# Attention over a long context: when its projection groups run, and where the weights are prepared

### What does this kernel compute?

```python
def cross_attention(x, cond, mask):          # x 128 x 512, cond 12544 x 512
    q = w8a8_linear(x, wq, bq)               # rows and weights rounded to 8-bit steps
    k = cond @ wk.T + bk                     # 16 heads of 32
    v = cond @ wv.T + bv
    scores = q @ k.T * inv_sqrt_d + mask     # per head
    o = softmax(scores) @ v
    return w8a8_linear(o, wo, bo)            # wo quantised by rows, too
```

### What does the change do?

- The order of the groups is now a list (`GROUPS`), in which the second and third chunk of a block are interleaved: key groups 2 and 3 of the second chunk come after the first two of the third.
- 9 groups run ahead of the first score, 20 in block 0, 24 in each of blocks 1 to 6, 17 in block 7 (3, 3, 2, 2, 2, 2, 2, 1 in its steps), 8 in block 8 (2, 2, 1, 1, 1, 1, 0, 0).
- The key ring has 13 pieces instead of 17; the 8 KiB that come free hold the turned output weights and their scales. The output weights are loaded in the first block, quantised on VectorE and turned on TensorE in its steps 1 to 6, through the PSUM bank of the rescaling factors.
- The key weights are loaded, split and waited for by head group; two of their four low parts go from GpSimd to VectorE. The query weights are loaded after the value weights. High parts of the value weights are made between the first evictions.
- VectorE transposes the four heads of a unit in one instruction instead of four.
- Contexts and masks are loaded block by block in one order; the weights of the later layers are loaded after the first two experts instead of before them.

```diff
-K_PIECES = 17
+K_PIECES = 13
 PROB_SLOTS = 3
 COLUMNS = UNITS * HEADS
...
-ALL_GROUPS = groups_before(NB)
-def part_at(c, m):
-    if c in [chunks_of(s)[-1] for s in range(BLOCKS)]:
-        return (0, 1, 4, 5, 6, 7, 2, 3)[m]
-    return m
-def group(n):
-    c, m = (0, n) if n < 6 else ((n - 6) // 8 + 1, (n - 6) % 8)
-    return c, part_at(c, m)
-def group_of(c, k):
-    return groups_before(c) + [part_at(c, m) for m in range(parts_of(c))].index(k)
+GROUPS = [(0, k) for k in range(6)] + [(1, k) for k in (0, 1, 4, 5, 6, 7, 2, 3)]
+for _s in range(1, BLOCKS - 1):
+    _a, _b, _c = chunks_of(_s)
+    GROUPS += [(_a, k) for k in range(8)] + [(_b, k) for k in (0, 1, 4, 5, 6, 7)] + [(_c, k) for k in (0, 1)]\
+        + [(_b, 2), (_b, 3)] + [(_c, k) for k in (4, 5, 6, 7, 2, 3)]
+_a, _b = chunks_of(BLOCKS - 1)
+GROUPS += [(_a, k) for k in (0, 1, 4, 5, 6, 7)] + [(_b, k) for k in (0, 1, 4, 5, 6, 7)]\
+    + [(_a, 2), (_b, 2), (_a, 3), (_b, 3)]
+PLACE = {g: n for n, g in enumerate(GROUPS)}
+ALL_GROUPS = len(GROUPS)
+def first_group(c):
+    return PLACE[(c, 0)]
+def groups_through(c):
+    return max(PLACE[(c, k)] for k in range(parts_of(c))) + 1
+def groups_for_keys(s, g):
+    return max(PLACE[(c, g)] for c in chunks_of(s)) + 1
+def groups_for_values(s):
+    return max(PLACE[(c, k)] for c in chunks_of(s) for k in range(G, parts_of(c))) + 1
 def groups_at(p):
...
     s, q = p // PAIRS, p % PAIRS
     if s == 0:
-        return 8 + 3 * q
+        return 9 + (5 * q + 1) // 2
     if s < BLOCKS - 2:
-        return 32 + 24 * (s - 1) + 3 * q
-    return 176 + 2 * q if s == BLOCKS - 2 else min(ALL_GROUPS, 192 + 3 * q)
+        return 29 + 24 * (s - 1) + 3 * q
+    if s == BLOCKS - 2:
+        return 173 + (0, 3, 6, 8, 10, 12, 14, 16)[q]
+    return 190 + (0, 2, 4, 5, 6, 7, 8, 8)[q]
...
-            by_head = wq.rearrange("(d r) c n -> r d c n", r=HG)
-            for r in range(HG):
-                sp.dma_start(wq_nat[D * r:D * (r + 1), :, :], by_head[r]).then_inc(wq_landed, 16)
+            for g in range(G):
+                sp.dma_start(wk_nat[:, :, g * P:(g + 1) * P], wkT[:, :, g * P:(g + 1) * P]).then_inc(wk_landed[g], 16)
...
             sp.dma_start(ident[:, :], eye).then_inc(const_landed, 16)
-            sp.dma_start(wv_nat[:, :, :], wvT).then_inc(wv_landed, 16)
             for dst, src in ((bq_c, bq), (bk_c, bk)):
                 for r in range(HG):
                     sp.dma_start(dst[D * r:D * (r + 1), :], src.rearrange("(d r) g -> r d g", r=HG)[r])\
                       .then_inc(bias_landed, 16)
+            sp.dma_start(wv_nat[:, :, :], wvT).then_inc(wv_landed, 16)
+            by_head = wq.rearrange("(d r) c n -> r d c n", r=HG)
+            for r in range(HG):
+                sp.dma_start(wq_nat[D * r:D * (r + 1), :, :], by_head[r]).then_inc(wq_landed, 16)
             load_ctx(1)
             for t in range(NT):
                 load_mask(0, t)
             for i in range(NI):
                 sp.dma_start(sel[Q * i:Q * (i + 1), :, :], eye[0:Q, 0:Q].unsqueeze(1).to_broadcast([Q, NI, Q]))\
                   .then_inc(sel_landed, 16)
-            for s in range(BLOCKS):
-                begin, end = groups_at(PAIRS * s) if s else 0, groups_at(PAIRS * (s + 1))
-                late = groups_at(PAIRS * s + PAIRS - 1)
-                for c in range(2, NB):
-                    if begin <= groups_before(c - 1) < late:
-                        load_ctx(c)
-                if s + 1 < BLOCKS:
-                    for t in range(NT):
-                        if t == 2:
-                            for c in range(2, NB):
-                                if late <= groups_before(c - 1) < end:
-                                    load_ctx(c)
-                        load_mask(s + 1, t)
-                if s == BLOCKS - 2:
-                    sp.wait_ge(projected, ALL_GROUPS)
-                    sp.dma_start(wo_nat[:, :, :], wo).then_inc(wo_landed, 16)
-                    for where, what in ((bv_b, bv), (bo_b, bo), (bkg2_b, g_bkg2), (bg_b, g_bg), (ids_sb, expert_ids)):
-                        sp.dma_start(where[:, :], what.partition_broadcast(P)).then_inc(tail_landed, 16)
-                    for where, what in ((w_kg1[:, :, :], g_wkg1), (w_kg2[:, :], g_wkg2), (upper_sb[:, :], upper),
-                                        (gate_sb[:, :, :], gateT)):
-                        sp.dma_start(where, what).then_inc(tail_landed, 16)
-                    for where, what in ((w_gv, g_wv), (w_gg, g_wg), (w_go, g_wo), (w_gq, g_wq), (w_gk, g_wk)):
-                        sp.dma_start(where[:, :, :], what.rearrange("(c p) n -> p c n", p=P)).then_inc(gla_landed, 16)
+            sp.dma_start(wo_nat[:, :, :], wo).then_inc(wo_landed, 16)
+            for s in range(1, BLOCKS):
+                for c in chunks_of(s):
+                    load_ctx(c)
+                for tile in range(NT):
+                    load_mask(s, tile)
             def load_expert(e):
                 held = experts_at[e % EXPERT_SLOTS]
             sp.wait_ge(applied, PAIRS * (BLOCKS - 1))
             for e in range(2):
                 load_expert(e)
+            sp.wait_ge(projected, ALL_GROUPS)
+            for where, what in ((bv_b, bv), (bo_b, bo), (bkg2_b, g_bkg2), (bg_b, g_bg), (ids_sb, expert_ids)):
+                sp.dma_start(where[:, :], what.partition_broadcast(P)).then_inc(tail_landed, 16)
+            for where, what in ((w_kg1[:, :, :], g_wkg1), (w_kg2[:, :], g_wkg2), (upper_sb[:, :], upper),
+                                (gate_sb[:, :, :], gateT)):
+                sp.dma_start(where, what).then_inc(tail_landed, 16)
+            for where, what in ((w_gv, g_wv), (w_gg, g_wg), (w_go, g_wo), (w_gq, g_wq), (w_gk, g_wk)):
+                sp.dma_start(where[:, :, :], what.rearrange("(c p) n -> p c n", p=P)).then_inc(gla_landed, 16)
             sp.wait_ge(scored, HEADS * ALL_UNITS)
             for e in range(2, 4):
...
                         tr = nc.tensor.transpose(view[:, to:to + P], w_q[:, k, c * P:(c + 1) * P], ident_bf[:, :])
                 return tr
-            pe.wait_ge(w_hi_ready, CC)
+            for n in range(4):
+                pe.wait_ge(w_hi_ready, n + 1)
+                pe.wait_ge(wk_lo_ready[n], 1)
+                project(n, 0)
+                project(n, 1)
+            pe.wait_ge(w_hi_ready, 2 * CC)
             pe.wait_ge(w_lo_ready, CC)
-            for n in range(4):
+            for n in range(4, 6):
                 project(n, 0)
                 project(n, 1)
             pe.wait_ge(ident_ready, 1)
             for c in range(CC):
                 nc.tensor.transpose(xqT_ps[:, c * T:(c + 1) * T], xq[:, c * P:(c + 1) * P], ident_bf[:, :])
             nc.tensor.transpose(bank["t1"][:, 0:T], x_scale_w[:, :], ident[:, :]).then_inc(quant_turned, 1)
-            pe.wait_ge(w_hi_ready, 2 * CC)
-            pe.wait_ge(w_lo_ready, 2 * CC)
-            for n in range(4, 6):
-                project(n, 0)
-                project(n, 1)
+            project(6, 0)
+            project(6, 1)
             pe.wait_ge(quant_ready, 2)
             turn_weight(wq_q, ("s0", "s1"), range(CC)).then_inc(quant_turned, 1)
-            for n in range(6, 8):
-                project(n, 0)
-                project(n, 1)
+            project(7, 0)
+            project(7, 1)
             pe.wait_ge(turned_kept, 2)
             for g in range(G):
                 for c in range(CC):
                     mm = nc.tensor.matmul(bank["t0"][:, g * T:(g + 1) * T], wqT[:, c, g * P:(g + 1) * P],
                                           xqT[:, c, :], start=(c == 0), stop=(c == CC - 1))
             mm.then_inc(q_made, 1)
+            project(8, 0)
+            project(8, 1)
             pe.wait_ge(q_ready, 1)
             for p in range(ALL_PAIRS):
                     apply(p - 2)
                 if p == WO_STEP + 3:
                     pe.wait_ge(wo_scale_ready, 1)
+                    for k in range(CC):
+                        tr = nc.tensor.transpose(bank["a"][:, k * P:(k + 1) * P], wo_scale_w[:, k, :], ident[:, :])
+                    tr.then_inc(wo_scale_turned, 1)
+                if p == WO_STEP + 4:
+                    pe.wait_ge(wo_scale_kept, 1)
                     pe.wait_ge(wo_ready, 1)
-                    pe.wait_ge(kept, ALL_GROUPS)
-                    for k in range(CC):
-                        tr = nc.tensor.transpose(bank["k"][:, k * P:(k + 1) * P], wo_scale_w[:, k, :], ident[:, :])
-                    tr.then_inc(wo_scale_turned, 1)
-                    turn_weight(wo_q, ("v",), (0, 1)).then_inc(wo_turned, 1)
+                    turn_weight(wo_q, ("a",), (0, 1)).then_inc(wo_turned, 1)
+                if p == WO_STEP + 5:
+                    pe.wait_ge(wo_kept, 1)
+                    turn_weight(wo_q, ("a",), (2, 3)).then_inc(wo_turned, 1)
                 for n in todo[1:]:
                     project(n, 0)
                     project(n, 1)
-            pe.wait_ge(wo_scale_kept, 1)
```

(165 more changed lines are left out.)

7 lines of the change are left out of this document (1 added, 6 removed), and 16 rows, old and new, of the table RING.

### Where does the old version spend its time?

One profiled execution on the slowest core, in us unless ns is written; L12 is line 12 of the kernel. 1 busy time (PEld: TensorE's weight loads), 2 busy tenths in 40 slices (PEclk: granted clock), 3 DMA queues, 4 the chain that ended last, 5 costly groups with the idle time before them and its releaser, 6 DMA issues.

```text
span 1021.2 us, 36673 instructions
## 1 busy us (share of the span) xinstructions
PE 950.4 (93%) x15617; PEld 684.2 (67%) x15619; DVE 774.8 (76%) x2442; ACT 584.1 (57%) x1556; POOL 202.6 (20%) x129
## 2 busy tenths in 40 slices
PE   2999999999999999999999999999999885588998
PEld 2777776777677667777777777767666653354886
DVE  6455558777887778777888887778799879845995
ACT  4155536665565556656666665666467554513874
POOL 6122102221122111211112211222011000001597
PEclk9899999999999999999999999999999996679999
DMA  8110221012112111301131022111210138350491
GB/s 215 43 44 2 59 60 43 28 34 60 43 44 58 19 43 43 73 5 44 43 75 44 3 55 64 43 41 20 59 44 4 23 96 280 125 187 1 156 354 56
DMA packets 83715, 69.75 MB, mean 68 GB/s; under 512 B 55376, under 2 KB 73696, under 8 KB 79968
## 3 DMA queue, kind: packets, MB, share of 16 engines
q1 hardware_dynamic: 83552, 67.42, 22.4%
HBM read 67.14 MB, written 0.26 MB: 66 GB/s over the span
## 4 chain that ended last, share of the span: by engine, by line
PE 79%; DVE 8%; POOL 5%; issue 3%; ACT 3%; DMA 1%; SPq 1%; POOLq 0%; DVEq 0%; ACTq 0%
PE bank_k L461 14%; PE bank_v L461 14%; PE bank_k L456 12%; PE bank_v L456 12%; PE bank_o L521 9%; PE bank_s L488 8%; POOL expert_lo L917 4%; DVE prob L968 2%; PE bank_s L705 2%; PE bank_t L488 1%; PE bank_a L499 1%; ACT prob L780 1%; DMA raw<-in_ctx_rest 1%; PE bank_t L480 1%; POOL c_lo L893 1%
## 5 line engine op out<-in xcount | busy, mean ns | idle before, releaser
L780 ACT ACTIVATE prob<-prob,neg_max 128x384 f32<-128x384 f32 (+2 forms) x576 | 330.1, 576 | 258.0 <-DVE neg_max L996 258.0
L968 DVE CUSTOM_DVE_ANT_0 prob<-bank_s,mask_sb,neg_max 128x384 f32<-128x384 f32 (+2 forms) x288 | 153.9, 572 | 169.2 <-PE bank_t L488 78.1
L980 DVE STREAM_TRANSPOSE probT<-prob 128x384 f32<-128x384 f32 (+2 forms) x576 | 260.4, 511 | 2.2
L893 POOL TENSOR_TENSOR c_lo<-raw,c_hi 128x512 fp32r<-128x512 f32 (+1 forms) x100 | 128.6, 1289 | 651.4 <-ACT c_hi L744 651.4
L968 DVE CUSTOM_DVE_ANT_0 prob<-bank_t,mask_sb,neg_max 128x384 f32<-128x384 f32 (+2 forms) x288 | 155.6, 579 | 0.0
L488 PE MATMUL bank_s<-k_ring,q_sb 32*32 32x384 f32 (+1 forms) x2048 | 114.6, 494 | 17.5 <-DVE nm_raw L968 17.4
L521 PEld LDWEIGHTS bank_o<-probT,v_ring 128*32 128x32 f32 x6272 | 96.6, 114 | 45.8 <-DVE probT L980 34.5
L488 PE MATMUL bank_t<-k_ring,q_sb 32*32 32x384 f32 (+1 forms) x2048 | 117.4, 494 | 0.0
L521 PE MATMUL bank_o<-probT,v_ring 128*32 128x64 f32 x6272 | 109.1, 226 | 4.1 <-issue 4.1
L780 ACT ACTIVATION_READ_ACCUMULATOR prob<-prob,neg_max 128x1 f32 x576 | 109.2, 190 | 0.0
L456 PE MATMUL bank_k<-c_hi,wk_hi 128*128 128x512 f32 (+1 forms) x200 | 81.8, 409 | 25.1 <-POOL wk_lo L900 17.7
(11 more groups left out here) (233 smaller groups left out, 1465.3 us busy)
## 6 DMA issues: line engine op xcount, KB each, us to landing
raw<-in_ctx_rest SPq DMA_DIRECT2D x24, 1024.0 KB, 5.0
expert<-in_wg SPq DMA_DIRECT2D x16, 512.0 KB, 5.2
expert<-in_wu SPq DMA_DIRECT2D x16, 512.0 KB, 6.3
expert<-in_wd SPq DMA_DIRECT2D x16, 512.0 KB, 7.4
mask_sb<-in_mask SPq DMA_DIRECT2D x112, 48.0 KB, 2.8
wk_nat<-in_wkT SPq DMA_DIRECT2D x1, 1024.0 KB, 8.5
wq_nat<-in_wq SPq DMA_DIRECT2D x4, 256.0 KB, 9.0
wv_nat<-in_wvT SPq DMA_DIRECT2D x1, 1024.0 KB, 12.2
```

The costliest lines, as they stand in the source:

```text
L780: nc.scalar.activation(held, held, ACT.Exp, bias=neg_max[s % 2][:, n:n + 1], scale=-1.0, accum_out=row_sum[s % 2][:, n:n + 1]).then_inc(pr ...
L893: nc.gpsimd.tensor_tensor(c_lo[c % 2][:, cc, 0:w], raw[c % 2][:, cc, 0:w], c_hi[c % 2][:, cc, 0:w].bitcast(F32), ALU.subtract)\
L968: nc.vector.tensor_tensor_reduce(out=prob[u % PROB_SLOTS][:, r, 0:w], in0=ps_head[r][:, 0:w], in1=mask_sb[:, t, 0:w], scale=-1.0, scalar=n ...
L980: nc.vector.transpose(probT[p % 2][:, r, 0:tiles_of(s), Q * (u % 2):Q * (u % 2 + 1)], prob[u % PROB_SLOTS][:, r, 0:cols_of(s)] .rearrange( ...
```

### How fast was the old version?

| | us |
|---|---|
| median of 3 runs | 1018.31 (1017.74 to 1018.56) |
| profiled execution, its own time | 1022.92 |
| its span | 1021.2 |
| TensorE busy (matmul) | 950.4, 93% |
| VectorE busy | 774.8, 76% |
| ScalarE busy | 584.1, 57% |
| GpSimd busy | 202.6, 20% |

### What was expected?

TensorE was taken to set the pace until the last block, VectorE there once the groups are done. 1018 - 15 (last block) - 4 (ahead of it) - 4 (start) = 995 us, range 984 to 1008.

### What happened to the run time?

The edit saved 1.3% of the run time.

| | before | changed |
|---|---|---|
| median, us | 1018.02 (1017.14 to 1018.56, 4 runs) | 1005.41 (1002.78 to 1006.22, 4 runs) |
| profiled execution: its own time, span | 1022.92, 1021.2 | 1005.6, 1003.9 |

The ratio is 0.9872 (95% interval 0.9853 to 0.9892): 12.6 us faster, where 23 were forecast. The profiled execution of the kernel before was 4.9 us above its median, so the two traces stand 17.3 us apart, 4.7 more than the medians. In the slices of the kernel before, the 24th digit of the DVE row is 8, not 7.

The account below looks back on a forecast made before the run.

Parts of the forecast that it names:

- the start: Until the first score: keys begin before all key weights are in, one group more is done; 4 us less.
- the stage up to the last block: From first score to last block, TensorE sets the pace and has fewer groups to project: net 4 us less.
- the last block: Block 8, where VectorE limits once TensorE's groups are done: three savings and one cost, together 15 us less.
- Groups spread over its steps: Last block: eight groups spread so that each fits beside VectorE's work, recovering about 7 us.
- The output weights' work off VectorE: Last block: maximum, scaling, roundings and copies of the output weights leave VectorE, 8 us less.
- One transposition for four: Last block: one VectorE transposition replaces four of 413 ns, saving about 3 us, partly lost waiting for the fourth exponential.
- Two groups more for TensorE: Last block: TensorE has 5.4 us more projection work, of which 3 us may show as cost.
- Three groups fewer: Between first score and last block: 181 groups left of 184, at 2.72 us each, 8.2 us less.
- the weights' turning: Block 0: the output weights' transposes, now done there, take 2 us of TensorE.
- 2 for block 7: Block 7: it has an uneven 17 groups and loses 2 us.
- the tighter group order: Counter-argument: TensorE stalls 3 to 4 us in each of seven blocks; with slower start about 1022 us; slower 0.07.
- The dependence that the forecast named: Start: every later group needs the context landing at 21.4 us behind the same bytes, so only 4 us were counted.

Follow-up runs that it names:

- the second pair: The changed kernel with the output weights' work in the last block again, rerun beside the unaltered changed kernel: 1005.8 us against 1007.56.
- the run beside the others: The changed kernel run again without an edit, on the same chip as two altered versions of it: 1007.56 us, ratio 0.9875.

### Why was the prediction right in direction and range, and nearly half of its gain did not come?

The forecast was 995 us (984 to 1008), the time 1005.4: 12.6 us faster instead of 23. In the two traces the difference is 17.3: against the forecast the start misses 1.2 us, the stage up to the last block 2.4, and the last block 2.2. The remaining 4.7 are the amount by which the profiled execution of the kernel before was slower than its median.

**The main cause is the last block: it fell from 80.1 to 67.3 us.** The forecast said 15 less, by three gains and one cost. Of the 12.6 us of the whole, 6.9 are shown in the time by putting one thing back alone, the spread groups; for the rest no single part is shown.

- Groups spread over its steps, put at 7 us. With the same eight groups crowded into the first three steps the last block took 73.6 us, 6.3 more, and the kernel 1012.3, 6.9 more. VectorE was busy for 58.45 us there and 58.43 in the changed kernel: it had the same work and idled 3.4 and 3.6 of 8 us while TensorE ran three groups in a row. This term was right (6.3 for 7), and it is the one gain of the changed kernel that shows in the time by itself.
- The output weights' work off VectorE, put at 8 us. Put back into the last block, it made that block 7.5 us longer. The term was right for the block, and nothing of it shows in the time: with that work put back the kernel took 1002.6 us, and 1005.8 beside 1007.6 of the changed kernel on another chip. Three to four of the 7.5 us were lost ahead of the last block: block 0 was 1.5 to 1.7 us shorter without that work (the forecast had 2), the first score 1.1 to 1.5 us earlier, and block 7 0.4 to 0.7 shorter. In the traces the changed kernel lost 3.6, 3.0 and 1.3 us more in blocks 1, 4 and 5 (3.8, 3.5 and 1.5 in the second pair), to stretches at half clock in blocks 1 and 4 and to stops of TensorE of 0.9 to 1.7 us in all three. But the profiled executions with the work put back were the fastest of four and of six, and the others of that kernel took up to 1010.9 us, at a mean clock down to 0.966 instead of 0.976. So these losses belong to the traced executions, it is not shown that the other order is free of them, and where the rest of the 7.5 us went is open.
- One transposition for four, put at 3 us: the mis-sized gain. It gave 0. With four per unit the last block took 66.7 us and the kernel 1005.1. VectorE did work less with the wide one, by 1.5 us (four records of 412 ns overlap and take 1.42 us together, the wide one 1.24). But the chain that ends last did not get shorter: the wide transposition starts only after the fourth exponential and then stands in the chain itself, with 8.7% of the block, while four narrow ones run beside the exponentials. The forecast named this wait and took it for a part of the gain; it ate all of it.
- Two groups more for TensorE, put at 3 us of cost: about 1. That is an estimate: with the groups crowded and the weights' work gone the block took 73.6 us, and 80.1 less 7.5 would be 72.6. That this cost was put too high hides most of the transposition's miss in the block's sum; that is luck.

**The step that failed most is the one ahead of the last block.** Three groups fewer (8.2 us), less 2 for the weights' turning and 2 for block 7, were to leave 4 us; the traces give 1.6, and even that only because the profiled execution of the kernel before carries 5.4 us of long blocks in this stage (its blocks 1 and 3 took 100.0 and 98.4 us, the others 96.5). Without those the stage would be 3.8 us longer in the changed kernel, whose own three long blocks carry 6.4 us; with undisturbed blocks in both it would be 2.6 shorter (754.3 against 756.9). Block 0 gave 9.7 and block 7 took 2.3, both near the sum. But each of the six blocks between, with the same 24 groups, takes 97.3 us instead of 96.5, and three of them more. The cause of the 0.8 more per undisturbed block is shown. With 15 groups ahead instead of 18, the last one projected before a block is a key group that its first score reads, and TensorE waits 0.8 us for ScalarE to evict it, seven times, 5.4 us; with a wait of 0.5 us for a transposition it idles 1.2 us per block, against 0.6 before, where it waited for a low part of the context. With one group more ahead of each block it idled 0.1 us, an undisturbed block took 96.0 us, and the kernel 995.6. The forecast named the tighter group order as its strongest counter-argument, but looked for the stall at the first application of the values and in the loads, and put nothing for it into the sum. The three long blocks are a second loss that it did not have. The new order of the groups, the smaller key ring and the new order of the loads were never put back alone, so their shares are not known.

**The start** was put at 4 us less and came 2.8 earlier. Keys did start earlier, at about 12.5 us instead of 17.7; but the second chunk landed at 23.5 us, and TensorE stood for 2.4 us until its low parts were done at 30.8. The dependence that the forecast named held, and the chunk came 2.1 us later than before, as its load was issued at 13.2 us instead of 9.8. (In the second trace of the same kernel it was issued at 11.5 and landed at 21.8, and the first score came only 0.2 us earlier, with a stretch at half clock behind the landing.) With the start of the kernel before put back, the first score came at 45.2 us instead of 41.1, yet the time stayed at 1007.7 against 1007.6. How much of the 12.6 us belongs to the start is open.

**The half-clock stretches.** In the changed kernel's trace the granted clock is 0.5 from 128.9 us to 135.8 and again for 3.4 us in block 4. Three stretches around the beginning of block 1:

```profile
119.00:125.50 6.50, 6.50 (x132) 4.99 (x130) 4.14 (x18) 2.94 (x12) 0.07 (x1) 1.00 0.36 57
125.50:128.90 3.40, 2.54 (x162) 1.60 (x162) 1.40 (x5) 3.16 (x13) 0.00 (x0) 1.00 0.12 19
128.90:135.80 6.90, 6.02 (x44) 3.68 (x44) 2.43 (x7) 0.98 (x3) 0.00 (x0) 0.51 0.01 2
```

TensorE is full until the boundary; then it waits 0.8 us for the key eviction, scores, and turns the factors in 128 matmuls of 32 by 32, idle for 0.86 of 3.4 us; then it runs at the lower of its two levels, 1.2 GHz. A like block without the stretch (with four transpositions per unit, stops of the same length) took 96.7 us instead of 99.5, so 6.8 us at half clock cost about 2.8.

The nine traces hold 63 beginnings of blocks 1 to 7. Behind 12 of them comes such a stretch, always 3.7 to 6.9 us after the beginning; behind 51 none does. TensorE had stopped for 0.7 to 2.0 us, without a releaser, in the midst of turning the factors at 7 of the 12 (1.3 us in block 4 of the changed kernel). Of the seven stops of 1.3 us or more at that place, six were followed by a stretch. With the wait of 0.8 us for the eviction and no such stop, 5 of 44 were. So in these traces half clock mostly follows the longer stop, and seldom the short wait alone. What stops TensorE, and what picks out the five, is not shown. The same program had its stretches at the same boundaries in two traces; in the traces with the weights' work put back (two) or one group more ahead (one) blocks 1 to 7 had none; with the old start they came in blocks 2 and 4. The Trainium skill ("TensorE: Matmul & The Clock Gate", Part 1: The HAM clock gate) says that the chip judges activity in windows that run freely and do not restart with the kernel. By that rule, boundaries at other instants would get other verdicts; the traces do not contradict it, and none proves it.

### What carries over to other kernels?

When two engines take turns as the limit, spread the filler work of the one over the steps in which the other is busy, and leave at least one item between a producer's last output and the step that reads it (here worth 1.3 us in each block). Measure what k instructions in a row take by their first start and last end, not by k times the mean record. Work moved into an earlier stage is priced only when the boundaries behind it are compared as well: here 7.5 us gained in one block did not show in the sum. And one trace is one execution: of the same kernel others took up to 9.8 us longer, so a loss seen in a trace alone is not yet a loss of the kernel.

### What did the runs show of the hardware that was not expected?

- Pauses of 0.7 to 2.8 us in all in TensorE's work at a block's boundary are at times followed by 3.4 to 6.8 us at half clock. Pause and half clock together made a block of 97.3 us last up to 101.0 (100.8 in the changed kernel). The unprofiled executions of the changed kernel go the same way: in the run beside the others they went from 1002.5 us at a mean clock of 0.976 to 1011.8 at 0.966.
- VectorE and GpSimd slow each other in the start. The four low parts of the second chunk took GpSimd 6.51 us while VectorE quantised the query weights, and VectorE's two roundings of 2,048 columns took 2.19 and 2.17 us there (in the kernel before, 6.54, 2.19 and 2.20 us):

```profile
24.28 6.51 POOL L911 TENSOR_TENSOR c_lo<-raw,c_hi 128x512 fp32r<-128x512 f32 x4 [2.48 <-ACT c_hi L749]
```

```profile
27.48 2.19 DVE L966 TENSOR_SCALAR wq_nat<-wq_nat 128x2048 f32<-128x2048 f32 x1
29.71 2.17 DVE L967 TENSOR_SCALAR wq_q<-wq_nat 128x2048 bf16<-128x2048 f32 x1
```

  A low part has a mean of 1.29 us in the profile before, and the same roundings of the output weights took 1.18 and 1.23 us in the last block of the kernel before, where GpSimd is idle. The Trainium skill ("SBUF — State Buffer", Who interferes with whom) says that such VectorE instructions can contend with GpSimd for one pair of ports, which one of them holds for a whole instruction; these durations agree. The new chain through the second chunk's low parts passes just there, so a later quantisation could bring the first score forward; that was not tried.
